# Row transposes by TensorE instead of the DMA queue, and attention scores issued in interleaved pairs of tiles

## The chip, the cores and the metric

The kernel runs on one core of a Trainium2 chip. The metric is device time in microseconds (us) of one execution. The engines of the core, each with its own in-order program, are TensorE (PE: matmuls and transposes, with its weight loads shown as PEld), VectorE (DVE), ScalarE (ACT), GpSimd (POOL) and SyncE (SP, which only issues DMAs here). They meet through semaphores. TensorE writes into PSUM, eight banks of 2 KB per partition; GpSimd cannot be given work on PSUM in this program, so DVE and ACT empty the banks.

## What is computed

Sixty-four images of 96x96 are cut into 36 patches and projected to 192 channels; each is joined with 128 text rows, which gives 164 rows of 192 channels per batch entry. Then come an attention layer with normalised queries and keys (kind A below), a second attention layer, whose form differs between the two halves of the batch (kinds L and S), and an MLP. Cut to what matters:

```
def attn(x, ...):                        # B=64, N=164, D=192, H=12, Hd=16
    xn  = layernorm(x, ln_g, ln_b)
    qkv = xn @ W_qkv + b_qkv             # three times (B, H, N, Hd)
    q, k = layernorm(q, ...), layernorm(k, ...)   # the first layer (A) only
    a   = softmax(q @ k.T * Hd ** -0.5, axis=-1)
    return (a @ v).reshape(B, N, D) @ W_proj + b_proj
# the second layer: h = h1 + attn2(layernorm(h1)) without norms of q and k,
# then out = h + mlp(layernorm(h)), gelu, hidden size 768
```

## The kernel before

**Tiling.** A unit is one pair of batch entries in one layer: 32 units of kind A, 16 of kind L, 16 of kind S, numbered n = 0 to 63. A unit's 328 rows lie in C = 3 chunks of 128 partitions: chunks 0 and 1 are the text rows of the two entries, chunk 2 holds both entries' 36 image rows (at partitions 0 and 64). After the 64 units the MLP runs over 32 pairs.

**Numbers are split in two.** Activations are cut into an fp16 high part and an fp16 remainder. `x_high` and `o_high` (ACT) write the high part of `xn` and of the attention output `on` into `xa` and `os_`; `x_low` and `o_low` (POOL) write the remainders. A product is then five matmuls (`split_product`).

**Row transposes.** The products need the rows transposed. SyncE does this with one DMA transpose per unit from `xa` to `xt` (`turn_x`) and one from `os_` to `ou` (`turn_o`); TensorE's `qk_product` waits for the first (`s_xt`), `proj` for the second (`s_ou`).

**Scores.** Each unit has twelve score tiles (t = 0 to 11; four per chunk), three heads each, and each tile fills one bank. They are computed twice: `max_scores` into banks `SM` for VectorE's row maximum (`maxes`, into `negmax`), and, after the maximum has been written into the query (`shift` by VectorE, `shift_transposes` by TensorE, two copies of `TP` banks to `qT`), `exp_scores` into banks `SE` for ScalarE's exponential (`exps`). A head's 64 contraction rows lie at partitions 0 to 63 when the head is even and 64 to 127 when it is odd; `heads_of` puts even heads in even tiles and odd heads in odd tiles. `score_tile` issues the heads of one tile one after the other, so all of one tile use the same half of the array's rows. Tiles of chunk 2 have six matmuls (two image entries per head), the others three.

**The order.** A loop step n works on four units at once, in an order written out by hand in `step` of each engine: K[2] is unit n+2 (load, statistics, norm, `qk_product`, `v_product`), K[1] is unit n+1 (`k_transposes`, `q_transposes`, most of `max_scores`), K[0] is unit n (last maximum tile, shift, exponentials, probabilities times values), K[-1] is unit n-1 (`o_transposes`, `o_norm`, `proj`, `adds`). For kind A there is the head normalisation of q and k as well: ACT `qk_square`, DVE `head_sums`, `head_variance`, ACT `head_log`, `head_power`, DVE `head_refine`, `head_norm`, with `gain` and `head_shift` on POOL. Before the change `head_sums` to `head_norm` stand at the end of a step, among the last maxima; VectorE empties one shifted-query bank and ScalarE the other. The lines that matter in the code:

```
for t in tiles:                            # exp_scores: one tile, one bank
    if t >= 2 or later(n, 1):
        pe.wait_ge(s_ex[t % 2], at(n, TILES // 2, t // 2))
    score_tile(n, t, SE, kT[u], qT[u]).then_inc(s_st[t % 2], 1)
```

Lines of the profile: L1408 is a score matmul, L1106 a maximum, L765 an exponential, L1322 and L1320 the products, L1362 and L1365 the transposes of heads, L1474 `o_transposes`, L1334 `tok`, L1116 and L1118 the two instructions of `shift`, L1045 `head_sums`, L1052 `head_variance`, L1076 `head_norm`, L1123 and L1128 `o_norm`, L1099 the copies to `qT` and `kT`, L551 `head_shift`, L556 and L558 `o_low` and `x_low`.

## Time and profile before

| | |
|---|---|
| median of 3 runs | 2448.73 us (2441.76 to 2451.88) |
| the profiled execution | 2435.38 us, of which 2433.6 us from first to last instruction |
| PE busy | 2109.0 us (87% of the span) |
| PEld busy | 1447.4 us (59%) |
| DVE busy | 1651.8 us (68%) |
| ACT busy | 1317.9 us (54%) |
| POOL busy | 960.2 us (39%) |

The `shift` of unit 0 is at 135.8 us and that of unit 63 at 1911.0 us: three quarters of the span are steps of the attention loop. Some 490 us of MLP follow. A row of a timeline gives the start in us from the span's start, the length in us, the engine, the line, the operation, what it writes and reads, the shapes, how many instructions it merges, and in brackets how long the engine was idle before it and what ended that. Instructions overlap on an engine by some hundredths of a microsecond, so the distance from one start to the next is what an instruction costs in a full queue. PEclk is the clock that TensorE was granted: 1.00 is 2.4 GHz and 0.50 is 1.2 GHz.

### The profile page before, as it was taken

To read this page: it belongs to the slowest core of one execution; us is meant where nothing else is said; L and a number is where in the kernel's file an instruction comes from. 1 tells how busy PE (TensorE), PEld (TensorE's weight loads), DVE (VectorE), ACT (ScalarE), POOL (GpSimd) and SP (SyncE) were. 2 spreads that over 40 slices of the span, in tenths; PEclk is the share of its full clock that TensorE was granted. 3 is DMA by queue.
4 is the path that set the end of the run, shared out by engine and by line. 5 is a ranking of instruction groups with operands and counts; after the bars stand their busy time and mean duration, and the time that the engine had idled before them with its cause. 6 is when DMAs were issued, how large, how long until landed. Compare 5 with 4: busy or idle time off the path is not lost. (4 is left out here: it accounts for less than half of the span.)

```text
span 2433.6 us, 69154 instructions
## 1 busy us (share of the span) xinstructions
PE 2109.0 (87%) x25808; PEld 1447.4 (59%) x25808; DVE 1651.8 (68%) x3831; ACT 1317.9 (54%) x2530; POOL 960.2 (39%) x954
## 2 busy tenths in 40 slices
PE   4389998999999998999999899999989677878888
PEld 3256565666666665655565566556555456667777
DVE  5667577777777777666565666656565366679998
ACT  0155466666666666555454555545454343457776
POOL 1234344434443344232222333322232155567775
PEclk9889699999999999888797888878787688999999
DMA  2011111221112111221111111211111112211110
GB/s 87 20 31 41 41 39 39 47 50 39 39 44 54 39 39 44 50 42 43 39 39 39 42 47 46 46 39 39 39 39 34 38 55 58 62 56 46 50 41 26
DMA packets 208133, 106.20 MB, mean 44 GB/s; under 512 B 158240, under 2 KB 195104, under 8 KB 207904
## 3 DMA queue, kind: packets, MB, share of 16 engines
q1 hardware_dynamic: 208032, 104.82, 17.2%
q8 instruction: 68, 1.11, 0.2%
q14 instruction: 33, 0.27, 0.0%
HBM read 40.09 MB, written 26.94 MB: 28 GB/s over the span
## 5 line engine op out<-in xcount | busy, mean ns | idle before, releaser
L1106 DVE TENSOR_REDUCE negmax<-bank 128x3 f32<-128x492 f32 (+1 forms) x768 | 499.6, 667 | 338.7 <-PE bank L1408 338.4
L765 ACT ACTIVATE probs<-bank 128x492 f32<-128x492 f32 (+1 forms) x768 | 430.0, 578 | 259.2 <-PE bank L1408 258.7
L1408 PE MATMUL bank<-qT,kT 64*128 64x164 f16 (+3 forms) x3072 | 367.1, 260 | 45.6 <-DVE qT L1099 41.7
L1408 PE MATMUL bank<-kT,qT 64*128 64x164 f16 (+3 forms) x3072 | 338.1, 247 | 4.4 <-DVE negmax L1106 3.5
L1408 PEld LDWEIGHTS bank<-qT,kT 64*128 64x128 f16 (+3 forms) x3072 | 181.5, 104 | 163.4 <-issue 81.9
L1408 PEld LDWEIGHTS bank<-kT,qT 64*128 64x128 f16 (+3 forms) x3072 | 167.8, 100 | 159.3 <-issue 88.3
L1630 PE MATMUL bank<-w_fc,probs 128*128 128x192 f16 (+5 forms) x3456 | 232.3, 226 | 29.0 <-DVE outb L1240 15.3
L1630 PEld LDWEIGHTS bank<-w_fc,probs 128*128 128x128 f16 (+1 forms) x3456 | 216.9, 104 | 46.4 <-DVE outb L1240 16.2
L556 POOL TENSOR_TENSOR os_<-on,os_ 128x192 f16<-128x192 f32 x64 | 35.2, 550 | 530.4 <-ACT os_ L784 530.4
L859 ACT ACTIVATE gT<-bank,b_fc 128x328 f32<-128x328 f32 x384 | 183.8, 536 | 97.9 <-PE bank L1609 76.2
L682 ACT ACTIVATE qk<-bank 128x384 f32<-128x384 f32 x192 | 94.1, 490 | 216.8 <-PE bank L1322 216.8
L1362 PE MATMUL bank<-idh,qs 128*128 128x128 f16 x1536 | 137.7, 229 | 83.3 <-DVE qs L1118 83.1
L542 POOL TENSOR_TENSOR qk<-qk,gains 128x1152 f32<-128x1152 f32 x32 | 84.7, 2647 | 298.0 <-ACT sq L704 298.0
L1142 DVE SCALAR_TENSOR_TENSOR outb<-bank,resb 128x192 f32<-128x192 f32 x192 | 62.7, 354 | 157.8 <-PE bank L1322 157.7
L1362 PEld LDWEIGHTS bank<-idh,qs 128*128 128x128 f16 x1536 | 91.7, 101 | 122.9 <-DVE qs L1118 60.2
L1099 DVE COPY qT<-bank 128x984 f16<-128x984 f16 x192 | 127.3, 663 | 51.8 <-PE bank L1365 51.8
L1439 PE MATMUL bank<-probs,v 128*32 128x164 f32 x3072 | 156.7, 325 | 0.4 <-ACT probs L765 0.4
L1322 PE MATMUL bank<-w_qkv_A,xt 128*128 128x384 f16 (+1 forms) x960 | 153.3, 296 | 0.0
L1249 DVE TENSOR_TENSOR probs<-gT,probs 128x328 f16<-128x328 f32 x128 | 100.7, 787 | 64.0 <-ACT probs L869 60.4
L635 POOL TENSOR_TENSOR probs<-gT,probs 128x328 f16<-128x328 f32 x128 | 115.4, 909 | 48.9 <-ACT probs L869 48.9
L519 POOL TENSOR_SCALAR resb<-hin,mv,rstd 128x192 f32<-128x192 f32 x96 | 95.7, 1007 | 90.0 <-DVE outb L1142 63.5
L504 POOL TENSOR_TENSOR rstd<-ve,neghalf 128x6 f32<-128x6 f32 x64 | 85.6, 1338 | 90.2 <-DVE ve L1027 90.2
(209 smaller groups left out, 4211.0 us busy)
## 6 DMA issues: line engine op xcount, KB each, us to landing
h_scratch<-outb SPq DMA_DIRECT2D x32, 288.0 KB, 2.2
hin<-h_scratch SPq DMA_DIRECT2D x32, 288.0 KB, 2.7
x_scratch<-outb SPq DMA_DIRECT2D x32, 288.0 KB, 2.1
hin<-in_txt SPq DMA_DIRECT2D x32, 192.0 KB, 2.4
oT<-x_scratch SPq DMA_DIRECT2D x32, 192.0 KB
qk<-h_scratch SPq DMA_DIRECT2D x32, 192.0 KB
out<-outb SPq DMA_DIRECT2D x32, 192.0 KB
patches<-in_patches SPq DMA_DIRECT2D x32, 100.0 KB, 2.1
```

The lines of the kernel that those rows point to most:

```text
L519: nc.gpsimd.tensor_scalar(resb[u][:, c, :], hin[u][:, c, :], mv[u][:, c, 0:1], rstd[u][:, 1, c:c + 1], ALU.subtract, ALU.mult).then_inc(s_ ...
L635: nc.gpsimd.tensor_tensor(gL[b][:, 1, :], gF[i % 2][:, 1, :], gH[b][:, 1, :], ALU.subtract).then_inc(m_lp, 1)
L765: nc.scalar.activation(probs[0:rows, c, heads_of(g), :], SE[t % 2][0:rows, 0:HG * SEQ].rearrange("p (h s) -> p h s", h=HG), ACT.Exp).then_ ...
L859: nc.scalar.activation(gF[i % 2][:, j, :], bank[j][:, 0:TOK], ACT.Gelu, bias=b_fc1[:, row, t:t + 1], scale=1.0 / WS).then_inc(m_g, 1)
L1099: V.tensor_copy(dst[par(n)][:, :, SEQ * b:SEQ * (b + 1)], heads_of_bank(src[b])).then_inc(s_done[b], 1)
L1106: V.tensor_reduce(out=negmax[par(n)][0:rows, c, heads_of(g)], in_=SM[t % 2][0:rows, 0:HG * SEQ].rearrange("p (h s) -> p h s", h=HG), op=AL ...
L1249: V.tensor_tensor(gL[b][:, 0, :], gF[i % 2][:, 0, :], gH[b][:, 0, :], ALU.subtract).then_inc(m_ld, 1)
L1322: last = mm(out, lhs[:, t, :], w[:, slot, cols], start=i == 0 and bias is None, stop=i == 4)
L1362: tr(half(bank_to)[:, t * SEQ:t * SEQ + TXT], src[:, H * b + 2 * t:H * b + 2 * t + 2, :].rearrange("p a k -> p (a k)"), idh[:, :])
L1408: last = mm(bank_of[t % 2][q:q + m, cols], lhs[r:r + BLK, h // 2, o:o + m], rhs[r:r + BLK, h // 2, SEQ * b:SEQ * (b + 1)], start=True, sto ...
L1439: last = mm(TP[b][q:q + 32, g * SEQ:(g + 1) * SEQ], v1[u][:, b, h, :], probs[:, b, h, :], start=g == 0, stop=False, tile_position=(0, q), ...
L1630: last = mm(yacc[c][0:r, 0:ch], g[b][:, j, c * P:c * P + r], w[:, slot, t, :], start=i == 0 and j == 0 and g is gH and slot == 0, stop=i = ...
```

## The change

SyncE's two DMA transposes per unit go. TensorE transposes the same rows (`x_transposes`, `ou_transposes`, nine 128x128 transposes each) into banks `KQ` and `TP`, and new `rows_copy` instructions empty them: three on ACT (`xt` chunks 0 and 1, `xt` chunk 2, `ou` chunks 0 and 1) and one on VectorE (`ou` chunk 2). The second shifted-query copy moves from ACT to VectorE. `score_pair` issues two tiles at once, alternating between the row halves, and waits until both banks are free. The step of every engine is written in a new order; the head normalisation of a kind A unit moves from the end of a step to the start of the next.

```
-            def turn_rows(src, dst, s_done):
-                sp.dma_start_transpose(dst[:, :, :, :].rearrange("p c t n -> p (c t) n"),
-                                       src[:, :, :].rearrange("p c n -> p (c n)")).then_inc(s_done, 16)
...
+            def transposes_rows(src, bank_to, i):
+                for m, c in enumerate(((0, 1), (2,))[i]):
+                    for t in range(3):
+                        last = tr(half(bank_to)[:, (3 * m + t) * P:(3 * m + t + 1) * P],
+                                  src[:, c, t * P:(t + 1) * P], idh[:, :])
+                return last
+
+            def x_transposes(n, i):
+                pe.wait_ge(s_xlo, at(n, 2, 2))
+                if later(n, 1):
+
+                    pe.wait_ge(s_qt[i], at(plus(n, -1), 1, 1))
+                transposes_rows(xa, KQ[i], i).then_inc(s_xtpe[i], 1)
+
+            def ou_transposes(n, i):
+
+                pe.wait_ge(s_olo, at(n, 2, 2))
+                transposes_rows(os_, TP[i], i).then_inc(s_oupe[i], 1)
...
+            def rows_copy(n, dst, src, s_pe, s_done, s_read, i):
+
+                c0, cn = ((0, 2), (2, 1))[i]
+                if later(n, 1):
+
+                    act.wait_ge(s_read, at(plus(n, -1), 2, 2))
+                act.wait_ge(s_pe[i], at(n, 1, 1))
+                nc.scalar.activation(dst[:, c0:c0 + cn, :, :].rearrange("p c t n -> p (c t n)"),
+                                     half(src[i])[:, 0:3 * cn * P], ACT.Copy).then_inc(s_done[i], 1)
...
+            def score_pair(n, j, bank_of, lhs, rhs, s_done):
+
+
+                c, g = divmod(2 * j, NHG)
                 for i in range(HG):
...
+                    for t in range(2):
+                        h = heads_of(g + t).start + 2 * i
+                        r = BLK * (h % 2)
...
+                        if i == HG - 1:
+                            last.then_inc(s_done[t], 1)
...
+            def exp_scores(n, j):
                 u = par(n)
...
+                if j or later(n, 1):
+
+                    for s in s_ex:
+                        pe.wait_ge(s, at(n, TILES // 2, j))
+                score_pair(n, j, SE, kT[u], qT[u], s_st)
```

GpSimd's step:

```
             def step(n, K):
+                if K[0]:
+                    residual_norm(plus(n, 0), K[0])
+                    residual(plus(n, 0), K[0])
                 if K[1]:
                     gain(plus(n, 1), K[1])
-                    head_shift(plus(n, 1), K[1])
                 if K[-1]:
                     o_low(plus(n, -1))
+                if K[1]:
+                    head_shift(plus(n, 1), K[1])
+                    clear_shift(plus(n, 1))
                 if K[2]:
                     power(plus(n, 2))
-                if K[1]:
-                    clear_shift(plus(n, 1))
-                if K[2]:
                     x_low(plus(n, 2))
-                if K[1]:
-                    residual_norm(plus(n, 1), K[1])
-                    residual(plus(n, 1), K[1])
```

**Place 1, VectorE, the start of a step of kind A.** `on` and `rden` are the normalised output and its denominators, `negmax` a maximum, `qs` written from `negmax` is the shift. Before:

```order
L1123 RECIPROCAL rden<-bank 128x12
L1128 TENSOR_TENSOR on<-bank,rden 128x192
L1105 ISA
L1106 TENSOR_REDUCE negmax<-bank 100x3
L1123 RECIPROCAL rden<-bank 128x12
L1128 TENSOR_TENSOR on<-bank,rden 128x192
L1116 TENSOR_TENSOR qs<-negmax 128x36
L1117 ISA
L1118 TENSOR_TENSOR qs<-negmax,qs 128x36
```

Between two parts of `o_norm` stands one maximum, and the shift follows. On VectorE at the same place now, in two pieces that follow one another but for `head_refine` and a register instruction (`hvar` are the head sums, `hve` the variance, `qk` from `qk` and `hrstd` is `head_norm`):

```order
L1123 TENSOR_TENSOR on<-bank,rden 128x192
L1029 ISA
L1030 TENSOR_REDUCE hvar<-sq 128x72
L1100 ISA
L1101 TENSOR_REDUCE negmax<-bank 100x3
L1037 SCALAR_TENSOR_TENSOR hve<-hvar,epsilon 128x72
L1101 TENSOR_REDUCE negmax<-bank 100x3
L1046 SCALAR_TENSOR_TENSOR newton<-hrstd 128x72
```

```order
L1101 TENSOR_REDUCE negmax<-bank 100x3
L1059 REGISTER_ALU
L1061 TENSOR_TENSOR qk<-qk,hrstd 128x1152
L1101 TENSOR_REDUCE negmax<-bank 100x3
L1093 COPY ou<-bank 128x384
L1111 TENSOR_TENSOR qs<-negmax 128x36
L1112 REGISTER_ALU
L1113 TENSOR_TENSOR qs<-negmax,qs 128x36
```

Four maxima and the whole head normalisation now stand ahead of the shift in a step, and `head_norm` is two instructions before it and a copy.

**Place 2, TensorE, the end of one step and the start of the next.** `os_` rows are `ou_transposes`, `oT` rows `o_transposes`, `tokw` is `tok`, and the first rows with `qs0` are `shift_transposes`. Before:

```order
L1320 MATMUL bank6<-b_row_A,both_rows 128x192
L1322 MATMUL bank6<-w_qkv_A,xt 128x192 x5
L1472 REGISTER_ALU
L1474 MATMUL bank4<-idf,oT 128x128 x3
L1329 ISA
L1332 REGISTER_ALU
L1334 MATMUL bank5<-tokw,patches0 100x192 x2
L1384 ISA
L1362 MATMUL bank4<-idh,qs0 128x128 x6
L1365 MATMUL bank4<-idh,qs0 128x36 x6
```

And TensorE there now:

```order
L1318 MATMUL bank6<-b_row_A,both_rows 128x192
L1320 MATMUL bank6<-w_qkv_A,xt 128x192 x5
L1367 MATMUL bank4<-idh,os_ 128x128 x6
L1367 MATMUL bank5<-idh,os_ 128x128 x3
L271 UNCONDITIONAL_BRANCH
L271 ISA
L1330 REGISTER_ALU
L1332 MATMUL bank5<-tokw,patches0 100x192 x2
L1397 REGISTER_ALU
L1356 MATMUL bank4<-idh,qs0 128x128 x6
L1359 MATMUL bank4<-idh,qs0 128x36 x6
```

The `o_transposes` have moved ahead of the last two maximum pairs, and the transposes of `os_` take their place.

**Place 3, TensorE, two kinds of score tiles in the middle of a step.** Before, whole tiles of one bank:

```order
L1439 MATMUL bank4<-probs,v1_0 32x164 x12
L1433 REGISTER_ALU
L1408 MATMUL bank3<-qT0,kT0 128x164 x3
L1408 MATMUL bank1<-kT1,qT1 128x164 x3
L1408 MATMUL bank0<-kT1,qT1 128x164 x3
L1362 MATMUL bank7<-idh,qs1 128x128 x6
```

Now, the last two heads of a text pair and the first part of an image pair:

```order
L1423 MATMUL bank0<-kT0,qT0 128x164
L1423 MATMUL bank1<-kT0,qT0 128x164
L1423 MATMUL bank2<-qT1,kT1 100x164
L1423 MATMUL bank2<-qT1,kT1 36x164
L1423 MATMUL bank3<-qT1,kT1 100x164
L1423 MATMUL bank3<-qT1,kT1 36x164
L1423 MATMUL bank2<-qT1,kT1 64x164
L1423 MATMUL bank2<-qT1,kT1 36x164
```

The two banks of a pair alternate, and in an image pair the wide first matmul (100 columns) of each tile stands between narrow ones.

## Rows read from the trace of the kernel before

**Rows 1.** Windows: length; busy PE, PEld, DVE, ACT, POOL; PEclk; DMA share; GB/s.

```profile
136.00:996.00 860.00, 791.60 (x10145) 519.90 (x10145) 630.90 (x1449) 519.64 (x956) 338.41 (x275) 0.91 0.18 42
996.00:1911.00 915.00, 838.53 (x10332) 543.65 (x10332) 552.23 (x1301) 479.56 (x859) 281.06 (x317) 0.83 0.17 41
723.44:750.70 27.26, 25.27 (x328) 16.64 (x328) 20.39 (x48) 16.79 (x32) 11.15 (x9) 0.94 0.18 43
1250.00:1277.30 27.30, 24.99 (x325) 16.50 (x324) 17.31 (x41) 15.12 (x27) 8.86 (x10) 0.87 0.18 43
1191.00:1225.20 34.20, 31.97 (x324) 19.24 (x322) 17.32 (x41) 15.01 (x28) 8.86 (x10) 0.65 0.14 35
```

**Rows 2.** Timeline of TensorE at the end of a kind A step.

```profile
720.21 0.58 PE L1408 MATMUL bank<-kT,qT 64*100 64x164 f16 x6
720.73 0.26 PE L1320 MATMUL bank<-b_row_A,both_rows 128*128 128x192 f16 x1
...
723.89 0.51 PE L1362 MATMUL bank<-idh,qs 128*128 128x128 f16 x6 [1.37 <-DVE qs L1118]
...
724.58 0.51 PE L1362 MATMUL bank<-idh,qs 128*128 128x128 f16 x6
```

**Rows 3.** Timeline of TensorE after the shift in a kind L step.

```profile
1225.36 0.51 PE L1362 MATMUL bank<-idh,qs 128*128 128x128 f16 x6 [1.38 <-DVE qs L1118]
...
1227.58 0.47 PE L1408 MATMUL bank<-qT,kT 64*128 64x164 f16 x6 [0.79 <-DVE qT L1099]
```

**Rows 4.** Timeline of TensorE, middle of a kind A step: score tiles and a product.

```profile
706.64 0.43 PE L1408 MATMUL bank<-kT,qT 64*128 64x164 f16 x6
707.01 0.51 PE L1362 MATMUL bank<-idh,qs 128*128 128x128 f16 x6
...
712.17 0.34 PE L1320 MATMUL bank<-b_row_A,both_rows 128*128 128x384 f16 x1
...
713.25 0.24 PE L1408 MATMUL bank<-kT,qT 64*128 64x164 f16 x1
713.26 0.27 PE L1408 MATMUL bank<-qT,kT 64*100 64x164 f16 x1
```

**Rows 5.** Page, DMA issues: median us from issue to landing.

```profile
ou<-os_ SPq DMA_TRANSPOSE x64, 3.2
```

**Rows 6.** Timeline of VectorE at the end of a kind A step.

```profile
715.72 1.34 DVE L1045 TENSOR_REDUCE hvar<-sq 128x72 f32<-128x1152 f32 x1
716.98 0.66 DVE L1106 TENSOR_REDUCE negmax<-bank 100x3 f32<-100x492 f32 x1
717.55 0.30 DVE L1052 SCALAR_TENSOR_TENSOR hve<-hvar,epsilon 128x72 f32<-128x72 f32 x1
...
719.16 1.35 DVE L1076 TENSOR_TENSOR qk<-qk,hrstd 128x1152 f32<-128x1152 f32 x1
720.42 0.23 DVE L1123 RECIPROCAL rden<-bank 128x12 f32<-128x12 f32 x1
720.68 0.36 DVE L1128 TENSOR_TENSOR on<-bank,rden 128x192 f32<-128x192 f32 x1
...
722.60 0.80 DVE L1116 TENSOR_TENSOR qs<-negmax 128x36 f16<-128x36 f32 x1
723.44 0.32 DVE L1118 TENSOR_TENSOR qs<-negmax,qs 128x36 f16<-128x36 f32 x1
```

**Rows 7.** Timeline of VectorE, the same instruction of the shift in a kind L step.

```profile
1224.56 0.31 DVE L1116 TENSOR_TENSOR qs<-negmax 128x36 f16<-128x36 f32 x1
```

**Rows 8.** Timeline of GpSimd at the end of a kind A step.

```profile
720.59 2.64 POOL L551 TENSOR_TENSOR qk<-qk,shifts 128x1152 f32<-128x1152 f32 x1 [2.82 <-DVE qk L1076]
723.53 0.55 POOL L556 TENSOR_TENSOR os_<-on,os_ 128x192 f16<-128x192 f32 x1 [0.31 <-ACT os_ L784]
724.04 0.91 POOL L558 TENSOR_TENSOR os_<-on,os_ 128x384 f16<-128x384 f32 x1
```

**Rows 9.** Timeline of VectorE: a copy out of a bank.

```profile
724.98 0.66 DVE L1099 COPY qT<-bank 128x984 f16<-128x984 f16 x1
```

More of the change, by code:

```diff
@@ L1148, in step @@
                     o_norm(plus(n, -1), 1)
+                    o_norm(plus(n, -1), 2)
+                if K[1]:
+                    head_sums(plus(n, 1), K[1])
+                if K[0]:
+                    maxes(plus(n, 0), (8,))
+                if K[1]:
+                    head_variance(plus(n, 1), K[1])
+                if K[0]:
+                    maxes(plus(n, 0), (9,))
+                if K[1]:
+                    head_refine(plus(n, 1), K[1])
                 if K[0]:
                     maxes(plus(n, 0), (11,))
+                if K[1]:
+                    head_norm(plus(n, 1), K[1])
+                if K[0]:
+                    maxes(plus(n, 0), (10,))
                 if K[-1]:
-                    o_norm(plus(n, -1), 2)
+                    rows_copy(plus(n, -1), ou, TP, s_oupe, s_ou, s_ype, 1)
                 if K[0]:
                     shift(plus(n, 0))
-                if K[2]:
-                    x_stats(plus(n, 2), K[2])
-                if K[0]:
                     heads_copy(plus(n, 0), qT, TP, s_qmpe, s_qm, 0)
+                    heads_copy(plus(n, 0), qT, TP, s_qmpe, s_qm, 1)
                 if K[1]:
```

258 lines of the change are left out of this document (106 added, 152 removed).

## The prediction
> **What bounds the kernel now.** I read the windows by stage first, then the timelines of one step. The attention loop takes 31 steps of kind A in 860 us, 27.7 us each, and 32 of kinds L and S in 915 us, 28.6 us each [rows 1]. TensorE is busy 92% of both stages and no other engine over 73%, so on the face of it TensorE's queue sets the step. Two things qualify that. First, once per step the queue stands still: the last maximum tile goes out at 720.21, and the transposes of the shifted query only start at 723.89, after 1.37 us idle for VectorE's shift; in kind L there are 1.38 us and soon after 0.79 us for a copy [rows 2, 3]. So the path that sets the step is TensorE's queue from the first exponential tile to the last maximum tile, and then VectorE from there to the shift and its copy. Second, the clock: an ordinary A step of 27.26 us was granted 0.94, an ordinary L step of 27.30 us 0.87, and a long L step of 34.20 us 0.65 [rows 1]. Time lost to the clock is at most (1 - clock) x length: 1.6, 3.5 and 12.0 us. L steps have no head normalisation and still last as long as A steps; the clock takes what they save. At full clock an A step would last about 27.3 - 1.5 = 25.8 us, an L step about 24.8 us (2.5 of the 3.5 us, since part of its slow stretch is waiting anyway).
>
> **Scores in pairs.** A text tile has three matmuls; two adjacent tiles of opposite row halves went from 706.64 to 707.01, 0.37 us for six [rows 4]. At 713.25 and 713.26 a matmul of a maximum tile and one of an exponential tile start 0.01 us apart [rows 4]: they are in opposite halves and run together. So halves do overlap when they are neighbours in the queue, and the pair makes it regular: about 0.33 us for a text pair. A single tile costs about 0.32 us where it stands alone (an estimate: half the heads, no overlap, and the 0.09 us by which the product before it is longer than its six matmuls at 0.165). Eight text pairs take 2.6 us instead of 5.1. An image tile takes 0.52 us (720.21 to 720.73) [rows 2]. Its pair lies between 0.52 (all overlapped) and 1.04 us (nothing). I take 0.88, near the upper end, because the wide first matmul of the second tile now comes between narrow ones of the first, and a change of shape looks dear already: six matmuls of an image tile take 0.52 us where six text ones of two tiles take 0.37. Four image pairs cost 3.5 instead of 4.2 us. Before, adding up the tiles of one A step start to start gives 8.0 us, since some overlapped already; now 6.1. That saves 1.9 us of TensorE per step.
>
> The Trainium skill has a rule here (TensorEngine Tiling (Array Packing), Key Properties): changing the tiling mode, not just the tile, drains the engine. By that rule the image pair is the dear one, as taken; without it the pair would be 0.52 and the step 1.4 us shorter in TensorE's queue. The trace of before does not show such a pair.
>
> **The price of a pair** is that it waits for both banks: TensorE can't refill one while the other is emptied. At places where ACT has two exponentials and a copy between two pairs I find waits of about 0.2 to 0.3 us, three per step.
>
> **Row transposes.** TensorE gets 18 more of 128x128 per step; six take 0.51 us from first start to last end [rows 2], so 1.0 (in a full queue) to 1.5 us. The DMA took 3.2 us from issue to landing [rows 5]; it was off the path but for waits of `proj` under 0.5 us. ACT gets three copies and loses one, some 1.1 us on an engine busy 16.8 of 27.3 us [rows 1]; VectorE gets a copy (0.66 us [rows 9]) and a short one, on 20.4 of 27.3. Neither becomes the bound as a sum. Net for TensorE: 1.9 - 1.0 = 0.9 us less per step.
>
> **The handoff at the step's end, kind A.** This is what decides. I count from the start of the third `qk_product` (0). The product costs 1.08 us with the change of shape behind it [rows 4], 0.98 without. The first `o_transposes` start at 0.98, the second at 1.35 (they wait for ACT's copies of `oT`), the third needs a bank that `o_norm` must empty: reciprocal and multiply are 0.26 + 0.36 [rows 6], and a handoff is about 0.1, so the third starts at 2.3 and `o_norm` is over at 3.4. Before, a maximum tile and a product stood between; now TensorE idles 0.5 us. Then VectorE goes through, in its new order: `head_sums` 1.26 (715.72 to 716.98), maximum 0.58, `head_variance` 0.3, maximum 0.67 to its end [rows 6]: 6.3. Only now may TensorE issue the last pair (it waits for both banks, and has been idle since 4.6, when its `v_product` ended); 6.4 + 0.9 = 7.3. VectorE: maximum 0.6, `head_norm` 1.26, maximum 0.6, the copy of `ou` 0.3: 10.1. The shift would follow and end at 11.1.
>
> It doesn't follow at once. In kind A the first instruction of the shift, L1116, took 0.80 us, in kind L 0.31 [rows 6, 7]. In kind A GpSimd's `head_shift` ran from 720.59 to 723.23 [rows 8], and L1116, begun at 722.60, ended at 723.40, 0.17 us after it. VectorE's additions of two SBUF operands stand still while GpSimd works. In the old order half a microsecond was lost so. Now `head_norm`, which starts `head_shift`, is one maximum and one copy ahead of the shift: `head_shift` runs from 9.2 to 11.9, the shift's first part ends at 12.1, its second (0.32) at 12.4, and TensorE starts at 12.5. The same can happen to `head_refine` beside `o_low` (0.55 + 0.91 us [rows 8]): up to 0.9 us more. So 12.5 to 13.4; I take 13.0. One bank's transposes 0.69 (723.89 to 724.58), their latency 0.16 and the copy 0.66 [rows 2, 9]: the first exponential pair at 14.6. From there to the next third product TensorE has 14.5 us of work of its own: a step of before is 25.8 us at full clock, of which some 2.3 us are idle (1.37 for the shift [rows 2], the rest small), so 23.5 us of work, now 22.6; of that about 8.1 us lie in the handoff just walked through (product 1.0, `o_transposes` 1.1, two image pairs 1.8, `v_product` 1.5, transposes of `os_` 0.5, `tok` 0.9, shift transposes 1.4, sums of starts in the same timeline). Waits for ACT add 0.8 us. That is 29.9 us, against 25.8 before at full clock.
>
> The Trainium skill states this too (SBUF — State Buffer, Terms, shared port pair): VectorE and GpSimd arbitrate for a port pair that is locked for a whole instruction, and the loser fully blocks. By that rule the wait above is real, and the trace agrees; without it the step would be 28.2 us.
>
> **The handoff, kinds L and S.** No head sums and no `head_shift`. `o_norm` over at 3.4, two maxima to 4.9, last pair 5.0 to 5.9, two maxima to 7.2, copy 7.5, shift (0.31 + 0.32) 8.1, transposes 8.2, exponential pair 9.9: plus 15.3 makes 25.2 us, against 24.8. The 0.9 us saved in the queue are spent on handoffs.
>
> **The clock.** The clock fell, in each step, behind the stretch with the idle time and the transposes. In A that stretch gets longer (4.6 to 14.6, of which TensorE works some 4 us); I add 1.1 us for A, less than now, as part of the slow time is waiting: 31.0. In L the idle time is in smaller pieces and proj and exponentials follow sooner; I add 2.5 us instead of the 3.8 that separate 28.6 from 24.8: 27.7.
>
> **The sum.** A: 31 x (31.0 - 27.7) = +102 us. L and S: 32 x (27.7 - 28.6) = -29 us. Setup and MLP have the same code. +73 us on the profiled execution's 2435 us; its median stands at 2448.7 us, which I add to: 2522 us. With each estimate at its ends (A 30.2 to 32, L and S 27 to 28.4) the forecast's own range is 2475 to 2575.
>
> **Rivals.**
> - **The clock stays up, and it is faster.** With shorter bursts of idle time L and S steps run at 25.4 us (-102 us) and A at 29.4 us (+53): 2400 us. For it: L has only 1.3 us left in its longest idle piece, and the long steps of 34.2 us, several of them, are all clock. Against: idle time in sum doesn't shrink. It decides if L falls under 26 us. Chance 0.22.
> - **The two halves cancel.** A 30.0 (+71), L and S 26.4 (-70): 2450 us. Chance 0.09.
> - **A steps also drop into a long slow stretch.** A 32.0 (+133), L and S as before (0): 2582 us. Chance 0.20.
> - **Pairs don't overlap.** Then text pairs cost 0.64, eight of them 2.5 us more, and image pairs 0.6 us more together: 3.1 x 63 = +195 on top, 2717 us. The two starts 0.01 us apart speak against it. Chance 0.03.
> - **The forecast:** chance 0.46.
>
> **How the numbers follow.** A change under 0.5% (12 us) is about what can't be told from none here. Faster 0.22 and the same 0.09 are the first two rivals; slower is 0.46 + 0.20 + 0.03 = 0.69. Leaving out the tail of the fastest case and the last rival, the range is 2400 to 2600.
>
> **What would show it.** In A: TensorE idle over 3 us between the last maximum pair and the shift's transposes, released by VectorE's shift, and the shift's first instruction longer than 1.5 us, ending 0.17 us after `head_shift`. An idle piece of about 1.7 us before the last maximum pair, released by a maximum. In L: one idle piece of about 1.3 us there. Score pairs at 0.33 and 0.88 us. No DMA in the waits of `proj`. The forecast is wrong if A steps last under 29 us, or if L and S steps run at a clock over 0.95.

## The result and the profile after

The changed kernel takes 2410.61 us (median of 4 runs, 2407.09 to 2413.74) against 2445.84 us for the kernel before, measured again beside it (median of 4): a ratio of 0.985, 95% interval 0.983 to 0.988. The forecast was 2522 us and slower; the time lies inside the range of 2400 to 2600 us, on the side that had a chance of 0.22. In the profiled executions the spans are 2433.6 and 2407.7 us, and from shift to shift:

| | before | after | forecast |
|---|---|---|---|
| kind A, 31 steps | 860.1 us (27.7 each) | 948.7 us (30.6 each) | 31.0 |
| kinds L and S, 32 steps | 915.0 us (28.6 each) | 802.8 us (25.1 each) | 27.7 |

A steps cost 88.6 us more, much as forecast (+102); L and S steps cost 112 us less instead of 29. The rest (setup, MLP) moved by 2 us. The windows of the changed kernel by stage, then an ordinary A and an ordinary S step, columns as in [rows 1]:

```profile
136.00:1085.00 949.00, 816.89 (x10703) 563.08 (x10703) 727.22 (x1511) 543.30 (x1018) 342.36 (x279) 0.83 0.06 19
1085.00:1888.00 803.00, 729.99 (x10899) 494.59 (x10899) 563.63 (x1365) 498.48 (x921) 279.93 (x316) 0.97 0.07 24
697.00:727.70 30.70, 26.51 (x347) 18.29 (x348) 23.68 (x50) 17.60 (x34) 11.17 (x10) 0.83 0.06 19
1615.00:1640.00 25.00, 22.78 (x350) 15.36 (x351) 17.99 (x44) 15.58 (x29) 8.85 (x10) 1.00 0.07 24
```

The granted clock has changed places: A from 0.91 to 0.83, L and S from 0.83 to 0.97. The time at 1.2 GHz, 2 x (1 - clock) x length, goes from 312 us in L and S to 56, and in A from 147 to 317.

**The handoff of kind A** on TensorE:

```profile
708.45 0.39 PE L1423 MATMUL bank<-kT,qT 64*128 64x164 f16 x6
708.77 0.34 PE L1318 MATMUL bank<-b_row_A,both_rows 128*128 128x384 f16 x1
...
709.76 0.82 PE L1490 MATMUL bank<-idf,oT 128*128 128x128 f32 x6
710.97 0.55 PE L1490 MATMUL bank<-idf,oT 128*128 128x128 f32 x3 [0.39 <-DVE on L1123]
711.44 0.96 PE L1423 MATMUL bank<-kT,qT 64*100 64x164 f16 x12
712.33 0.26 PE L1318 MATMUL bank<-b_row_A,both_rows 128*128 128x192 f16 x1
...
715.16 0.93 PE L1423 MATMUL bank<-kT,qT 64*100 64x164 f16 x12 [1.66 <-DVE negmax L1101]
...
716.89 1.17 PE L1367 MATMUL bank<-idh,os_ 128*128 128x128 f16 x9
719.36 1.57 PE L1332 MATMUL bank<-tokw,patches 128*100 128x192 f32 x4 [1.29 <-DVE ou L1093]
721.64 0.82 PE L1356 MATMUL bank<-idh,qs 128*128 128x128 f16 x6 [0.71 <-DVE qs L1113]
...
723.53 0.32 PE L1423 MATMUL bank<-qT,kT 64*128 64x164 f16 x1
```

These rows answer to [rows 2, 4]. The idle piece ahead of the last maximum pair is 1.66 us. The text pair costs 0.32 us start to start (708.45 to 708.77), the image pair 0.89 (711.44 to 712.33). The transposes of the shifted query run at the low clock: 0.82 us where six took 0.51. VectorE and GpSimd in the same stretch, answering to [rows 6, 8]:

```profile
715.68 0.83 DVE L1052 SCALAR_TENSOR_TENSOR hrstd<-newton,hrstd 128x72 f32<-128x72 f32 x1
716.44 0.66 DVE L1101 TENSOR_REDUCE negmax<-bank 100x3 f32<-100x492 f32 x1
717.02 1.34 DVE L1061 TENSOR_TENSOR qk<-qk,hrstd 128x1152 f32<-128x1152 f32 x1
718.29 0.66 DVE L1101 TENSOR_REDUCE negmax<-bank 100x3 f32<-100x492 f32 x1
718.87 0.34 DVE L1093 COPY ou<-bank 128x384 f16<-128x384 f16 x1
719.13 2.10 DVE L1111 TENSOR_TENSOR qs<-negmax 128x36 f16<-128x36 f32 x1
721.26 0.32 DVE L1113 TENSOR_TENSOR qs<-negmax,qs 128x36 f16<-128x36 f32 x1
```

```profile
715.52 0.91 POOL L536 TENSOR_TENSOR os_<-on,os_ 128x384 f16<-128x384 f32 x1
718.44 2.61 POOL L529 TENSOR_TENSOR qk<-qk,shifts 128x1152 f32<-128x1152 f32 x1 [2.01 <-DVE qk L1061]
```

The shift's first part takes 2.10 us and ends at 721.23, 0.18 us after `head_shift` at 721.05. The last part of `head_refine` (L1052) is also stretched, beside `o_low`: 0.83 us, where it takes 0.23 in e1 below, where GpSimd is idle at that time.

**Kind S**, answering to [rows 3]. The wait ahead of the transposes is 1.1 us. The one behind them is 0.27 us in the first step shown and under 0.1 in the next, where there were 0.79:

```profile
1613.28 0.51 PE L1356 MATMUL bank<-idh,qs 128*128 128x128 f16 x6 [1.08 <-DVE qs L1113]
...
1614.99 0.39 PE L1423 MATMUL bank<-qT,kT 64*128 64x164 f16 x6 [0.27 <-DVE qT L1084]
1615.31 1.00 PE L1320 MATMUL bank<-w_prj_S,ou 128*128 128x192 f16 x10
...
1629.89 0.34 PE L1318 MATMUL bank<-b_row_S,both_rows 128*128 128x384 f16 x1
...
1634.91 0.93 PE L1423 MATMUL bank<-kT,qT 64*100 64x164 f16 x12 [0.29 <-DVE negmax L1101]
...
1638.04 0.51 PE L1356 MATMUL bank<-idh,qs 128*128 128x128 f16 x6 [1.10 <-DVE qs L1113]
...
1639.56 0.39 PE L1423 MATMUL bank<-qT,kT 64*128 64x164 f16 x6
```

### The profile page after: what moved, and what is told of

Read it like the earlier page. It is cut to its first block, busy times and chain, and to the rows that moved or that the text cites. A ratio compares the mean times of both kernels' runs of the same rounds, so it can differ in the third digit from the quotient of the medians.

```text
span 2407.7 us, 71908 instructions
## 1 busy us (share of the span) xinstructions
PE 2030.5 (84%) x26960; PEld 1444.0 (60%) x26960; DVE 1759.3 (73%) x3959; ACT 1363.0 (57%) x2658; POOL 961.4 (40%) x954
## 4 chain that ended last, share of the span: by engine, by line
PE 55%; DVE 21%; issue 12%; POOL 6%; ACT 5%; DMA 1%; ACTq 0%; DVEq 0%; SPq 0%; POOLq 0%
PE bank L1423 13%; PE bank L1320 11%; PE bank L1356 6%; PE bank L1455 5%; DVE negmax L1101 5%; PE bank L1479 4%; DVE qs L1111 3%; PE bank L1632 3%; ACT probs L752 3%; PE bank L1359 3%; PE bank L1490 2%; PE bank L1367 2%; PE bank L1318 2%; POOL resb L601 2%; DVE hvar L1030 2%
## 5 line engine op out<-in xcount | busy, mean ns | idle before, releaser
L1101 DVE TENSOR_REDUCE negmax<-bank 128x3 f32<-128x492 f32 (+1 forms) x768 | 482.9, 664 | 303.5 <-PE bank L1423 303.5
L752 ACT ACTIVATE probs<-bank 128x492 f32<-128x492 f32 (+1 forms) x768 | 404.9, 583 | 213.7 <-PE bank L1423 210.1
L1423 PE MATMUL bank<-kT,qT 64*128 64x164 f16 (+3 forms) x3072 | 222.2, 241 | 63.2 <-DVE negmax L1101 63.1
L1084 DVE COPY qT<-bank 128x984 f16<-128x984 f16 x256 | 171.8, 671 | 127.6 <-PE bank L1359 126.6
L1423 PE MATMUL bank<-qT,kT 64*128 64x164 f16 (+3 forms) x3072 | 237.6, 247 | 18.9 <-ACT probs L752 8.0
L1423 PEld LDWEIGHTS bank<-kT,qT 64*128 64x128 f16 (+3 forms) x3072 | 113.8, 98 | 177.8 <-issue 135.7
L1356 PE MATMUL bank<-idh,qs 128*128 128x128 f16 x1536 | 153.0, 246 | 64.8 <-DVE qs L1113 64.3
L1423 PEld LDWEIGHTS bank<-qT,kT 64*128 64x128 f16 (+3 forms) x3072 | 127.3, 99 | 81.0 <-ACT probs L752 23.2
L670 ACT ACTIVATE v<-bank 128x384 f32<-128x384 f32 (+1 forms) x128 | 51.9, 406 | 124.3 <-PE bank L1320 124.3
L1611 PE MATMUL bank<-kT,w_fc_L 128*128 128x328 f16 x480 | 88.1, 346 | 36.2 <-DVE kT L1227 35.5
```

Source lines behind the costliest of these rows:

```text
L752: nc.scalar.activation(probs[0:rows, c, heads_of(g), :], SE[t % 2][0:rows, 0:HG * SEQ].rearrange("p (h s) -> p h s", h=HG), ACT.Exp).then_ ...
L1084: V.tensor_copy(dst[par(n)][:, :, SEQ * b:SEQ * (b + 1)], heads_of_bank(src[b])).then_inc(s_done[b], 1)
L1101: V.tensor_reduce(out=negmax[par(n)][0:rows, c, heads_of(g)], in_=SM[t % 2][0:rows, 0:HG * SEQ].rearrange("p (h s) -> p h s", h=HG), op=AL ...
L1356: tr(half(bank_to)[:, t * SEQ:t * SEQ + TXT], src[:, H * b + 2 * t:H * b + 2 * t + 2, :].rearrange("p a k -> p (a k)"), idh[:, :])
L1423: last = mm(bank_of[t][q:q + m, cols], lhs[r:r + BLK, h // 2, o:o + m], rhs[r:r + BLK, h // 2, SEQ * b:SEQ * (b + 1)], start=True, stop=True)
```

## The experiments

"Low" is time at 1.2 GHz in us, summed over the stage from the clock records. Steps are means from shift to shift, in us. Ratios are to the kernel before, each with its 95% interval. The kernel before was measured again beside each group of runs, with medians of 2434 to 2446 us, and a ratio is to those; medians from different groups compare to about 10 us. All steps and low times are of the profiled execution.

| kernel | median | ratio | A (low) | L, S (low) |
|---|---|---|---|---|
| before | 2445.84 | 1 | 27.75 (147) | 28.59 (312) |
| changed | 2410.61 | 0.985 (0.983 to 0.988) | 30.60 (317) | 25.09 (56) |
| e10 before, first wait filled | 2415.49 | 0.989 (0.986 to 0.993) | 27.53 (123) | 28.15 (227) |
| e14 before, second wait filled | 2336.83 | 0.962 (0.957 to 0.966) | 27.00 (102) | 26.27 (71) |
| e12b before, both filled | 2296.02 | 0.944 (0.939 to 0.948) | 26.10 (14) | 25.60 (11) |
| e11 changed, waits filled | 2361.90 | 0.968 (0.965 to 0.971) | 29.46 (24) | 24.69 (11) |
| e5 transposes of k in front | 2551.29 | 1.048 (1.042 to 1.054) | 32.92 (430) | 27.38 (169) |
| e15 e5, its wait filled | 2511.12 | 1.033 (1.030 to 1.037) | 32.29 (358) | 26.56 (70) |
| e6 short `head_shift` | 2369.61 | 0.974 (0.968 to 0.979) | 29.22 (233) | 25.12 (60) |
| e1 head norm earlier | 2364.49 | 0.971 (0.965 to 0.976) | 29.10 (168) | 25.17 (65) |
| e2 wide matmuls first | 2352.54 | 0.966 (0.961 to 0.972) | 30.05 (317) | 23.84 (62) |
| e4 tile after tile | 2427.55 | 0.997 (0.994 to 1.000) | 30.95 (327) | 25.23 (41) |
| e7 both row transposes by DMA | 2451.53 | 1.007 (1.003 to 1.011) | 30.73 (235) | 26.00 (103) |
| e8 those of x by DMA | 2441.52 | 1.002 (1.000 to 1.005) | 30.83 (324) | 25.59 (48) |
| e3 e1 and e2 | 2295.62 | 0.942 (0.939 to 0.944) | 28.15 (151) | 23.87 (66) |
| e13 e3, waits filled | 2250.57 | 0.924 (0.920 to 0.928) | 27.40 (1) | 23.28 (3) |

### The clock: useless matmuls in the waits

`fill` writes into a bank that the next scores overwrite:

```
+            def fill(k):
+                for _ in range(k):
+                    mm(SE[0][:, 0:2 * D], idh[:, :], w_qkv["A"][:, 0, 0:2 * D], start=True, stop=True)
...
                 if K[0]:
+                    fill(8)
                     shift_transposes(plus(n, 0), 0, None)
                     shift_transposes(plus(n, 0), 1, K[2])
+                    fill(2 if K[1] == "A" else 4)
                     exp_scores(plus(n, 0), (1,))
```

That is e12b. e10 has only the first `fill`, e14 only the second.

> The kernel before, with eight extra matmuls of 384 columns into a free bank where TensorE waits for VectorE's shift; their results are read by nobody, nothing is left out. At 2.4 GHz they take 1.3 us, as long as the wait. Theory 1 (L and S steps of before are long only because the clock falls after that idle piece): clock of 996 to 1911 us from 0.83 to 0.93 or more, L and S steps from 28.6 us to 25 to 26.5 us, 60 to 110 us faster in all, by adding useless work. Theory 2 (L and S steps are set by waits, and the low clock only stretches work that would wait anyway): L and S within 0.5 us of 28.6 us, or longer.

> The kernel before, with eight useless matmuls in its wait for the shift and two (kind A) or four (kinds L and S) more behind the transposes of the shifted query, where TensorE waits 0.79 us for VectorE's copy; their results are overwritten. Theory: what the kernel before lost in L and S steps (28.6 us each, against 25.1 of the changed kernel) is the clock, and it fell because of the two waits together. With both filled, L and S steps run at 25.4 to 25.9 us with under 80 us at the low clock, A steps at 27.3 to 27.6 as with the first wait filled: 2340 to 2365 us. Rival: the slow stretches come from the transposes themselves or from anything else, and the changed kernel gained its 3.5 us per step from real work (pairs): L and S stay at 27.5 us or more, 2400 to 2425 us.

> The kernel before, with useless matmuls only in the second wait, behind the transposes of the shifted query (two in kind A, four in kinds L and S); the 1.37 us ahead of them stay idle. Theory 1: it takes both waits, so filling either one helps little: A 27.2 to 27.7, L and S 27.5 to 28.3 us, 2390 to 2430 us. Theory 2: the clock is decided by what follows the transposes, and the wait ahead of them does it no harm: A 26.1 to 26.5, L and S 25.6 to 26.2 us with under 80 us at the low clock, 2300 to 2330 us. I lean to theory 2, since the changed kernel keeps a wait of 1.1 us ahead of the transposes in L and S and still runs at 0.97.

Windows of e10, of e14 and of e12b, stage A and then L and S:

```profile
136.00:989.00 853.00, 819.41 (x10393) 538.78 (x10392) 630.13 (x1447) 519.40 (x955) 338.64 (x276) 0.93 0.18 43
989.00:1890.00 901.00, 856.96 (x10589) 552.67 (x10588) 551.84 (x1302) 478.11 (x858) 281.12 (x317) 0.87 0.18 42
```

```profile
138.00:975.00 837.00, 783.25 (x10208) 510.83 (x10208) 630.34 (x1449) 520.69 (x956) 338.88 (x277) 0.94 0.18 44
975.00:1816.00 841.00, 775.75 (x10464) 503.54 (x10462) 550.95 (x1297) 476.86 (x858) 281.59 (x319) 0.96 0.19 45
```

```profile
138.00:947.00 809.00, 789.18 (x10462) 515.49 (x10460) 630.72 (x1449) 519.96 (x956) 338.84 (x275) 0.99 0.19 45
947.00:1766.00 819.00, 794.16 (x10714) 515.36 (x10713) 551.09 (x1300) 476.93 (x858) 281.46 (x317) 0.99 0.20 46
```

The kernel before gets 140 us faster (2435.8 us beside e12b, against 2296.0) by matmuls that compute nothing, and beats the changed one (ratio 0.944 against 0.985): more than either theory of e12b allowed, since A gained as well. e10 taken alone came out as its second theory said (28.15 us, within 0.5 of 28.6, clock 0.87 and not 0.93); e14 and e12b show that this was no proof that the clock costs nothing. The two waits are not alike. Filling the longer one, ahead of the transposes, gives 0.44 us per L or S step. Filling the shorter one behind them gives 2.3 us. In L and S e14 went as its second theory said (clock 0.96), in A only half of it.

The same in the changed kernel is e11, with nine matmuls ahead of the last maximum pair of kind A, eight (A) or five (L, S) behind `ou_transposes` and four (A) behind `tok`.

> The changed kernel with extra matmuls of 384 columns into a free bank where TensorE idles: in kind A nine ahead of the last maximum pair, eight behind the transposes of the output rows and four ahead of the shift's transposes, in L and S five behind the transposes of the output rows. Their results are read by nobody, nothing is left out. Theory 1 (A steps lose about 1.1 us to the clock): the slow 10.2 us per A step shrink, clock of 136 to 1085 us from 0.83 to 0.92 or more, A steps from 30.6 to 29.0 to 30.0 us, L and S within 0.3 us of 25.1. Theory 2 (the A step is VectorE's chain alone): A steps at 30.4 us or more even where the clock is up.

A goes from clock 0.83 to 0.99 and from 30.60 to 29.46 us: the clock cost 1.14 us there (forecast 1.1). L and S go from 25.09 to 24.69. Useless matmuls can also delay what follows them, so the lengths of e11 and e12b are upper bounds of what a step lasts at full clock.

### The clock: a wait put back

In e5 the transposes of k come together, right behind the first exponential pair, where `ks` isn't there yet:

```
                     exp_scores(plus(n, 0), 0)
-                if K[-1]:
-                    proj(plus(n, -1), K[-1], K[0], K[1], (0, 1))
                 if K[1]:
                     k_transposes(plus(n, 1), 0)
+                    k_transposes(plus(n, 1), 1)
                 if K[0]:
                     exp_scores(plus(n, 0), 1)
-                if K[1]:
-                    k_transposes(plus(n, 1), 1)
                 if K[-1]:
+                    proj(plus(n, -1), K[-1], K[0], K[1], (0, 1))
                     proj(plus(n, -1), K[-1], K[0], K[1], (2,))
```

e15 adds five useless matmuls into bank `KQ[0]` ahead of the wait for `ks`.

> The changed kernel with TensorE's two k transposes moved together, right behind the first exponential pair and ahead of the projection (as the kernel before has them); the projections follow. Nothing is left out. Theory 1 (the clock of kinds L and S stayed up because matmuls follow the idle piece and the shift's transposes at once): with four transposes of a bank behind the idle piece the clock falls again in L and S, granted clock of 1085 to 1888 us from 0.97 to 0.90 or less, steps from 24.6 to 25.8 us now to 26 us or more, in all 30 to 90 us slower. Theory 2 (the clock stays up because the idle time comes in shorter pieces, whatever stands between them): clock 0.96 or more in L and S and the total within 1% of 2411 us. In both, kind A stays at 30 to 31 us a step.

> The changed kernel with both transposes of k right behind the first exponential pair (2551 us, A 32.9, L and S 27.4 us, 169 us of L and S at the low clock), and five useless matmuls into the bank of those transposes in the wait of 1 us ahead of them. Theory 1: idle time close behind the transposes brings the clock down: with it filled, L and S run at 25.6 to 26.1 us with under 80 us at the low clock, 2460 to 2510 us in all. Theory 2: a long row of transposes does it, whether TensorE waits between them or not: L and S stay at 27 us or more, 2530 us or more.

In e5 TensorE waits 1.0 us there, and the clock of L and S falls from 0.97 to 0.90. With that wait filled (e15) it is 0.96, and 0.82 us of the 2.3 per step come back. Most of the rest is the order's own: steps of e5 and e15 without any low time take 25.7 to 25.9 us, such steps of the changed kernel 24.6 to 24.8. So the clocks of both first theories came out, but not the times: e5 lost 141 us instead of 30 to 90, since A grew by 2.3 us as well, which neither theory had, and e15's L and S steps took 26.6 us and not 25.6 to 26.1. Windows of e5 and of e15, L and S:

```profile
1158.00:2034.00 876.00, 768.64 (x10899) 520.57 (x10899) 561.51 (x1365) 502.77 (x921) 279.89 (x316) 0.90 0.07 22
```

```profile
1133.00:1985.00 852.00, 766.03 (x11092) 507.89 (x11089) 561.83 (x1366) 499.92 (x923) 280.92 (x319) 0.96 0.07 22
```

In L and S idle time close behind the transposes is what brings the clock down, more than the transposes themselves and more than idle time ahead of them. In A, where more idle time is spread over the handoff, filling one place helps less (e14 0.75, e15 0.63 us) than filling all (e12b 1.65).

### Port and chain in kind A

e6 lets `head_shift` add to 2 of 192 columns only (the shift of the others is left out):

```
-                nc.gpsimd.tensor_tensor(qk[:, :, :, :], qk[:, :, :, :],
-                                        shifts[:, :, :].unsqueeze(2).to_broadcast([P, 2, C, D]),
+                nc.gpsimd.tensor_tensor(qk[:, :, :, 0:2], qk[:, :, :, 0:2],
+                                        shifts[:, :, 0:2].unsqueeze(2).to_broadcast([P, 2, C, 2]),
```

> The changed kernel with GpSimd's head_shift cut to 2 of 192 columns per row (the rest of that addition is left out). It prices head_shift beside VectorE's shift. Theory 1 (the shift's first instruction stands still until GpSimd's head_shift has ended): that instruction falls from 2.10 us to 0.31, TensorE's idle time before the shift's transposes in kind A falls by as much, and an A step goes from 30.7 to 28 to 29.5 us, 40 to 85 us in all. Theory 2 (the 2.10 us are a wait for a semaphore that is only booked as length, or the time of the instruction itself): the length stays over 1.5 us and the total within 1% of 2411 us. Kinds L and S have no head_shift and should not move in either.

GpSimd's instruction and the shift behind it, which takes 0.30 instead of 2.10 us:

```profile
718.80 0.21 POOL L529 TENSOR_TENSOR qk<-qk,shifts 128x12 f32<-128x12 f32 x1 [2.01 <-DVE qk L1061]
```

```profile
719.49 0.30 DVE L1111 TENSOR_TENSOR qs<-negmax 128x36 f16<-128x36 f32 x1
719.83 0.32 DVE L1113 TENSOR_TENSOR qs<-negmax,qs 128x36 f16<-128x36 f32 x1
```

The row gets 1.8 us shorter, the A step 1.38 us. The low time of A falls by 84 us with it (317 to 233), and what of the 1.38 us is the clock isn't separated. e1 keeps the work and shortens the chain: the head sums move to the end of the step before, and the third `qk_product` of kind A ahead of `pv_images`.

```
                 if K[1]:
-                    head_sums(plus(n, 1), K[1])
-                if K[0]:
-                    maxes(plus(n, 0), (8,))
-                if K[1]:
                     head_variance(plus(n, 1), K[1])
...
                     maxes(plus(n, 1), (6,))
+                if K[2]:
+                    head_sums(plus(n, 2), K[2])
```

> The changed kernel, kind A steps only: the last q and k product and the fourth maximum pair go ahead of the image products of probabilities and values, ACT squares at once, VectorE takes head_sums at the end of a step, and variance and refinement ahead of the maxima. Nothing is left out. Theory 1 (kind A is set by VectorE's chain from the squares to the shift): A steps fall from 30.7 us to 27.3 to 29, 50 to 105 us in all. Theory 2 (kind A is set by TensorE's slow clock, 10.2 us at 1.2 GHz in each step, whatever VectorE does): A steps stay at 30 to 31 us. Kinds L and S stay at about 25 us in both.

The A step gets 1.50 us shorter, just short of what was expected. The port blocks the other way too: in 13 of the 31 A steps `o_low` (L536) took 2.62 us instead of 0.91 beside `head_norm`. That isn't what was missing, though, for these steps are no longer than the others (29.0 us in the mean against 29.3). In the step shown both instructions are stretched, `o_low` and then the shift (1.64 us):

```profile
717.90 1.34 DVE L1063 TENSOR_TENSOR qk<-qk,hrstd 128x1152 f32<-128x1152 f32 x1
...
721.12 1.64 DVE L1113 TENSOR_TENSOR qs<-negmax 128x36 f16<-128x36 f32 x1
```

```profile
717.38 2.62 POOL L536 TENSOR_TENSOR os_<-on,os_ 128x384 f16<-128x384 f32 x1
719.97 2.61 POOL L529 TENSOR_TENSOR qk<-qk,shifts 128x1152 f32<-128x1152 f32 x1
```

### The pairs

e2 turns the two inner loops round, so that the two wide matmuls of an image pair (100 columns) stand together, ahead of the ten narrow ones:

```
                 for i in range(HG):
-                    for t in range(2):
...
-                        for b in ((c,) if c < 2 else (0, 1)):
+                    for b in ((c,) if c < 2 else (0, 1)):
+                        for t in range(2):
```

e4 issues the tiles of a pair one after the other (`for t in range(2)` outermost).

> The changed kernel with the matmuls of an image pair in another order: both wide ones (100 columns) first, then all narrow ones, so the shape changes once in a pair instead of three times. Nothing is left out. Theory 1 (each change of shape costs TensorE some 0.1 to 0.15 us): an image pair goes from 0.86 us to 0.5 to 0.6, four of them 1.2 us per step, and the step falls by 0.6 to 1.2 us in every kind, 40 to 75 us in all. Theory 2 (the pair is bound by the twelve matmuls and their weight loads, not by changes of shape): 0.8 us or more, the total within 1% of 2411 us. The Trainium skill states in TensorEngine Tiling (Array Packing), Key Properties, that changing the mode drains the engine; by that rule theory 1 holds.

> The changed kernel, with the two tiles of a pair issued one after the other and no longer in alternation; both banks are still waited for together, and the order of everything else is the same. My theory of pairs: text pairs go from 0.32 us to 0.37 to 0.40, image pairs from 0.86 to 1.0, twenty of 24 pairs in the queue: 1.0 to 1.5 us more per step, 60 to 95 us in all, 2470 to 2505 us. Rival: neighbouring tiles of opposite halves overlap at their seam whichever way they are issued and the drain of an image tile is paid once and not six times: image pairs get shorter (0.7 us), text pairs stay, 2370 to 2410 us.

An image pair in e2, and in e4, with what follows it:

```profile
701.40 0.59 PE L1422 MATMUL bank<-kT,qT 64*100 64x164 f16 x12
701.92 0.26 PE L1318 MATMUL bank<-b_row_A,both_rows 128*128 128x192 f16 x1
```

```profile
1624.74 1.10 PE L1423 MATMUL bank<-kT,qT 64*100 64x164 f16 x12
1625.77 0.26 PE L1318 MATMUL bank<-b_row_S,both_rows 128*128 128x192 f16 x1
```

The image pair takes 0.52 us in e2, against 0.89 in the changed kernel and 1.03 tile after tile (e4). 0.52 us is what a single image tile took before [rows 2], so wide beside wide the second tile is free. For text pairs what I expected of e4 was wrong. One takes 0.32 us there as well:

```profile
706.55 0.39 PE L1423 MATMUL bank<-qT,kT 64*128 64x164 f16 x6
706.87 0.51 PE L1356 MATMUL bank<-idh,qs 128*128 128x128 f16 x6
```

The alternation is worth 0.35 us per A step and 0.14 per L or S step, 15 us in all, where 60 to 95 were expected. (A unit has twelve pairs and not the 24 that the expectation counts.) Four image pairs at 0.14 us would be 0.56 us per step; why less shows in the step isn't settled. Standing next to each other is enough for text tiles. The Trainium skill's rule (TensorEngine Tiling (Array Packing), Key Properties), that a change of the tiling mode drains the engine while a change of tile doesn't, fits these prices: the wide and the narrow form change once inside a pair in e2 and three times in the other two orders. It doesn't tell 0.89 from 1.03; there the order differs only in whether the two tiles alternate.

### Row transposes back on the DMA queue

e7 gives both back to the DMA queue, e8 those of x alone; pairs and order stay.

The edit for x, the same in both (shortened):

```
+                if K[2]:
+                    turn_x(plus(n, 2))
...
                 if K[2]:
-                    x_transposes(plus(n, 2), 0)
```

> The changed kernel with both row transposes back in SyncE's DMA queue: no x_transposes or ou_transposes, no rows_copy, the waits of before. Nothing is left out. Theory 1 (the row transposes on TensorE are a cost of 1 us per step, the rest of the change carries the gain, and the DMA lands before its reader needs it): steps 0.5 to 1.2 us shorter in every kind, 30 to 75 us in all. Theory 2 (rows turned by TensorE are what lets the projections follow the shift at once, so they carry the gain in L and S): projections wait for the DMA, the clock of L and S falls under 0.93 and their steps are 26 us or more.

> The changed kernel, with only the rows of x transposed by the DMA queue again (nine transposes of TensorE and two copies of ScalarE less per step), those of the output still on TensorE. Both row transposes on the DMA queue together gave 2451 us, 41 us more than the changed kernel, with waits of 0.57 to 1.15 us for the DMA of x. Theory: the DMA of x lands too late for its product in the new order, and it alone explains it: the product waits 0.5 us or more in each L and S step, L and S 25.7 to 26.2 us, A 30.6 to 30.9, 2430 to 2455 us. Rival: the output's DMA held the queue ahead of it; alone, x lands 1 us sooner, the wait is gone and 0.5 us of TensorE's work per step is saved: 2370 to 2400 us.

I expected e7 to gain, and it lost 41 us to the changed kernel. e8, which lost 31, tells why; its time came out as its theory said. In the new order the DMA of x lands after its product's turn, and TensorE waits for it (e8):

```profile
1620.01 0.93 PE L1446 MATMUL bank<-qT,kT 64*100 64x164 f16 x12 [0.17 <-ACT probs L772]
1622.05 0.40 PE L1337 MATMUL bank<-b_row_S,both_rows 128*128 128x384 f16 x1 [1.11 <-DMA xt<-xa]
```

That takes back more than TensorE saves: L and S steps are 0.50 us longer. In e7 another 0.4 us of wait stands ahead of the shift's transposes (1.52 instead of 1.10 us). The trace explains it. In an S step of the changed kernel the nine transposes of `os_` (0.67 us) stand ahead of that wait, and from the last maximum pair to the shift's transposes it is 3.13 us (1634.91 to 1638.04); in e7, without them, 3.05 us. They stand in the shadow of VectorE's shift, so taking them out only makes the wait longer.

### Together

> The two edits that were faster by themselves, together: kind A's squares and head sums early, and the wide matmuls of an image pair first. Nothing is left out. Theory 1 (they act on different parts of the step, VectorE's chain and TensorE's queue): the gains add, A steps 28.0 to 28.6 us, L and S 23.8 us, 2290 to 2320 us in all. Theory 2 (in kind A both only shorten the way to the same wait, so that the second gives nothing): A steps at 29 us, 2325 us or more.

> The changed kernel with all three edits: head normalisation of kind A pulled forward, the wide matmuls of an image pair first, and useless matmuls in TensorE's waits ahead of the output transposes, the last maximum pair and the shift. Theory: the three causes are separate (port blocking, change of tile form, clock), so the gains add: A 27.1 to 27.6 us, L and S 23.2 to 23.7 us, clock over 0.97, 2235 to 2265 us. Rival: with the chain on VectorE as the end of the step, useless matmuls only delay what follows them: A 28.0 or more, L and S 23.8, 2285 us or more.

The gains of e1 and e2 add, and a little more: 46 and 58 us alone, 115 together. e13 puts useless matmuls on top (in kind A four ahead of `o_transposes`, three ahead of the last maximum pair, three behind `ou_transposes` and five behind `tok`; in L and S five behind `ou_transposes`). It came out as its first theory said, and is the fastest version at 2250.57 us. Its A step still has two waits for VectorE's chain:

```profile
709.82 0.59 PE L1419 MATMUL bank<-kT,qT 64*100 64x164 f16 x12 [0.68 <-DVE negmax L1103]
712.69 0.86 PE L1329 MATMUL bank<-tokw,patches 128*100 128x192 f32 x4 [0.69 <-DVE ou L1095]
```

## Why the prediction was wrong

**The step that failed** is "in L the idle time is in smaller pieces and proj and exponentials follow sooner; I add 2.5 us": the clock's term of L and S. It measured 0.40 us (25.09 less the 24.69 of e11). Smaller idle pieces and matmuls that follow sooner were seen rightly; what failed is that only 1.3 us were taken off for them. The filled kernels split every step into its length at nearly full clock (0.99) and the price of the clock:

| | before | after | as predicted, before | as predicted, after |
|---|---|---|---|---|
| A | 26.10 + 1.65 | 29.46 + 1.14 | 25.8 + 1.9 | 29.9 + 1.1 |
| L, S | 25.60 + 2.99 | 24.69 + 0.40 | 24.8 + 3.8 | 25.2 + 2.5 |

The time of before was known, so only the terms of after count in the error. The clock of L and S was 2.1 us a step too dear, 32 x 2.1 = 67 us; their length at full clock 0.5 us too long, 16 us; A 0.4 us too long, 12 us. With 0.4 us for the clock in L and S and all else kept, the forecast would have been 2455 us, with their true length as well 2439 us. So that term alone turns a clear loss into about no change, not into the gain. Of the rest, 13 us come from adding a difference read in an execution of 2435 us to the median of 2449.

Read across, the table says what the change is: at full clock it costs 31 x 3.36 - 32 x 0.91 = 75 us, and the clock gives back 31 x 0.51 + 32 x 2.59 = 99 us. That is -24 us, and the spans differ by -26.

**Why the clock stayed up.** I took idle time for what counts, and its sum hardly shrank (76 us in the L and S stage before, 73 after). The runs show that its place counts. Filling the wait of 0.79 us behind the transposes is worth 2.3 us per L or S step, filling the 1.4 us ahead of them 0.4 (e14, e10). The changed kernel keeps 1.1 us ahead of them, but has only 0.27 behind: its first exponential pair starts 1.71 us after the first of those transposes (1613.28 to 1614.99), before it was 2.22 [rows 3]. A wait of 1 us put back one score pair later, with the transposes of k, brought the clock from 0.97 to 0.90, and filling it brought 0.96 (e5, e15), so the place of those transposes is at most a small part of it. That the shorter wait went is thus what freed the clock of L and S. No run puts a wait back directly behind the shift's transposes.

What took the wait away is VectorE's new order. In the L step of before, VectorE works on the statistics of the next unit between the shift and its copy; in the changed kernel it stands idle when the bank is ready, and copies at once. No run changes that order alone; the rows show it, before and after:

```profile
1226.30 0.65 DVE L1027 TENSOR_SCALAR ve<-mv 128x3 f32<-128x3 f32 x2
1226.87 0.66 DVE L1099 COPY qT<-bank 128x984 f16<-128x984 f16 x1
```

```profile
1614.07 1.36 DVE L1084 COPY qT<-bank 128x984 f16<-128x984 f16 x2 [0.85 <-PE bank L1359]
```

The copy starts 1.51 us after the first of the shift's transposes there (1225.36) and 0.79 us here (1613.28).

The rival with the chance of 0.22 named this outcome, but its A was too short (29.4) and its L too long (25.4); that its 2400 us come so near 2411 is partly two errors that cancel.

**Point by point.**
- *Kind A's handoff: right.* From the start of the third product: `o_transposes` at 0.99 us (walked: 0.98), the third at 2.20 (2.3), last pair at 6.39 (6.4), transposes of the shift at 12.87 (13.0), first exponential pair at 14.76 (14.6). In e11, at the full clock that the walk assumed, the last two are at 12.88 and 14.59. Only the idle time is split otherwise: 1.29 us ahead of `tok`, which waits for VectorE's copy of `ou`, and 0.71 behind it, 2.0 us in two pieces and not one piece over 3.
- *Port: right.* 2.10 us, ended 0.18 us behind `head_shift`. e6 prices it at 1.38 us of the step, a change of the clock included; the walk had 1.7 (29.9 less 28.2). One sum in it is off: 10.1 and a shift of 0.63 us end at 10.7 and not at 11.1. The forecast doesn't use that number.
- *Kinds L and S, handoff: right.* Last pair at 5.02 (5.0), transposes at 8.15 (8.2), exponential pair at 9.67 (9.9). The idle piece ahead of the transposes is 1.1 us (1.3). The full-clock length of before was taken from one window's clock, 24.8 for 25.60; so a gain of 0.91 us looked like a loss of 0.4.
- *Pairs: right in size* (0.32 and 0.89 for 0.33 and 0.88), and in reason: e2 shows that the wide matmul between narrow ones makes the image pair dear, and e4 that text tiles overlap as neighbours, as the prediction read from [rows 4], without alternating.
- *DMA waits of `proj`: gone*, as said. The prediction charged TensorE 1.0 us per step for the row transposes. e7 and e8 show that in the new order they are worth more than they cost: without them it loses 41 and 31 us.
- *Own test.* "Wrong if L and S run at a clock over 0.95": they ran at 0.97.

What stays open: of the 3.36 us by which A is longer at full clock, e1 and e2 take 2.06 off (e11 to e13), and 1.30 are left that no run takes apart. How far the 0.27 us that is left behind the transposes accounts for the last 0.40 us of clock in L and S wasn't tried either.

## What to carry to other kernels

Before costing a change on a TensorE-bound kernel, find what its step would last at full clock: fill its waits with useless matmuls into a bank that is about to be overwritten, and read the step again. Ask of each wait what TensorE does on either side; one of 0.8 us behind a row of transposes cost five times as much here as one of 1.4 us ahead of it. When two tiles share the array's rows in pairs, put matmuls of one form next to each other.

## What was not expected of the hardware

- Useless matmuls make a kernel faster: -6% for the kernel before (e12b), -2% for the changed one (e11), through a clock of 0.99 in place of 0.87 and 0.89 in the attention steps.
- The shared port holds GpSimd up too: `o_low` took 2.62 us for 0.91 beside `head_norm` in 13 A steps of e1. The Trainium skill (SBUF — State Buffer, Terms, shared port pair) says that the two arbitrate for the pair and that the loser fully blocks; e1 agrees that GpSimd can be the loser, and I had looked at VectorE's side alone. The recorded starts don't tell who loses: in those 13 steps `o_low` started 0.51 or 0.52 us before `head_norm` and was held up; where it started 0.58 us or more before it, it took 0.91 us and `head_norm` 1.46 to 1.54 instead of 1.34.
- Twelve score matmuls of two image tiles take as long as six of one, 0.52 us, if no narrow one stands between the wide ones (e2).
